# Writing out the loop over the graph ticks of a graph-attention and expert kernel

### What does this kernel compute?

```python
h = layernorm(x)                                   # 32 x 256 x 256
s = leaky_relu(h @ w_src [:, None] + h @ w_dst [None, :] + b, 0.2)
s = where(adj + eye == 0, -inf, s)
x = x + softmax(s) @ h                             # per graph
t = layernorm(x)                                   # 8192 tokens
w, idx = top_k(t @ Wg + bg, 2); w = softmax(w)
y_e = silu(t @ W1[e] + b1[e]) @ W2[e] + b2[e]      # 256 -> 1024 -> 256
x = x + sum over the two chosen experts of w * y_e
```

### What was edited?

`ticks` writes all 46 ticks out for every engine. The loop is gone, and with it the register that held the graph's number in ticks 16 to 31: semaphore values, addresses and buffer numbers of these ticks are constants. The order of the instructions on each engine is the same.

```diff
         def ticks(eng, tick):
-            for k in range(2 * U):
-                tick(At(U, k // U, k % U))
-            with eng.Fori(2, GRAPHS // U) as m:
-                for k in range(U):
-                    tick(At(U, m, k))
-            for k in range(GRAPHS, STAGES):
+            for k in range(STAGES):
                 tick(At(U, k // U, k % U))
```

### What does the profiler show before the change?

One profiled execution on the slowest core, in us unless ns is written; L12 is line 12 of the kernel. 1 busy time (PEld: TensorE's weight loads), 2 busy tenths in 40 slices (PEclk: granted clock), 3 DMA queues, 4 the chain that ended last, 5 costly groups with the idle time before them and its releaser, 6 DMA issues.

```text
span 1106.5 us, 31171 instructions
## 1 busy us (share of the span) xinstructions
PE 987.8 (89%) x8241; PEld 855.4 (77%) x8258; DVE 652.6 (59%) x1788; ACT 508.3 (46%) x1123; POOL 466.0 (42%) x496
## 2 busy tenths in 40 slices
PE   4898998896119989999999999999999999999993
PEld 3777776775108878888888888888888888888883
DVE  4798998986707774554554545545455454554551
ACT  2687776775315653343343433434334344343340
POOL 3336777778851333333333333333333333333332
PEclk9899998997559999999999999999999999999997
DMA  5444555534565853433333333333433433333332
GB/s 188 159 128 126 187 161 169 160 122 154 189 203 154 193 121 45 57 53 50 51 53 48 52 53 43 53 52 48 53 54 45 57 53 43 54 44 55 53 37 26
DMA packets 161604, 100.77 MB, mean 91 GB/s; under 512 B 101840, under 2 KB 155280, under 8 KB 161424
## 3 DMA queue, kind: packets, MB, share of 16 engines
q1 hardware_dynamic: 134960, 64.50, 23.6%
q0 software_dynamic: 26592, 35.67, 18.9%
HBM read 34.95 MB, written 46.57 MB: 74 GB/s over the span
## 4 chain that ended last, share of the span: by engine, by line
PE 68%; DVE 10%; issue 9%; POOL 6%; ACT 3%; DMA 2%; ACTq 1%; DVEq 1%; SPq 0%; POOLq 0%; another core or an unknown queue 0%
PE o_ps L1267 32%; PE bank L1247 28%; POOL expert_rows L538 5%; PE o_ps L1138 3%; PE bank L1152 2%; DVE row_region L1074 1%; PE bank L1164 1%; DMA out_dram<-yout,place_tok 1%; DVE row_region L1072 1%; DVE ysum L1084 1%; PE bank L1198 1%; DVE row_region L869 1%; ACT W L661 1%; DVE stat L761 1%; ACT act L693 1%
## 5 line engine op out<-in xcount | busy, mean ns | idle before, releaser
L1247 PE MATMUL bank<-xT,W 128*128 128x256 f16 x3408 | 386.2, 274 | 43.5 <-DMA xT<-expert_rows 40.9
L1247 PEld LDWEIGHTS bank<-xT,W 128*128 x3408 | 333.9, 98 | 84.7 <-issue 44.4
L1267 PE MATMUL o_ps<-W,row_region 128*128 x3408 | 383.8, 273 | 4.4 <-issue 0.9
L566 POOL DMA_INDIRECT out_dram<-yout,place_tok x142 | 239.4, 1686 | 331.1 <-DMA out_dram<-yout,place_tok 246.2
L1267 PEld LDWEIGHTS o_ps<-W,row_region 128*128 128x128 f16 x3408 | 330.5, 98 | 51.8 <-issue 13.8
L693 ACT ACTIVATE act<-bank,b1T 128x256 f32<-128x256 f32 x568 | 232.3, 470 | 89.7 <-DVE row_region L1074 46.2
L705 ACT ACTIVATE yout<-ysum,place_w 128x256 f32<-128x256 f32 x142 | 64.4, 500 | 364.9 <-DVE ysum L1084 299.7
L1072 DVE CAST row_region<-act 128x512 f16<-128x512 f32 x284 | 122.8, 432 | 164.1 <-ACT act L693 163.3
L1074 DVE TENSOR_TENSOR row_region<-act,row_region 128x512 f16<-128x512 f32 x284 | 196.7, 693 | 9.8
L1084 DVE SCALAR_TENSOR_TENSOR ysum<-o_ps,b_sb 128x512 f32<-128x512 f32 x71 | 49.0, 691 | 181.1 <-PE o_ps L1267 179.8
L538 POOL DMA_INDIRECT expert_rows<-row_region,slot x128 | 137.8, 1077 | 41.4 <-issue 37.1
(11 more groups left out here) (131 smaller groups left out, 727.3 us busy)
## 6 DMA issues: line engine op xcount, KB each, us to landing
stage<-in_L_ffn_W_dram SPq DMA_DIRECT2D x16, 1024.0 KB, 5.8
W<-in_x_dram SPq DMA_DIRECT2D x32, 256.0 KB, 3.0
W<-in_adj_dram SPq DMA_DIRECT2D x32, 256.0 KB, 4.2
out_dram<-W SPq DMA_DIRECT2D x16, 256.0 KB, 3.2
out_dram<-x SPq DMA_DIRECT2D x16, 256.0 KB, 3.2
expert_rows<-template SPq DMA_DIRECT2D x9, 260.0 KB, 2.6
out_dram<-yout,place_tok POOLq DMA_INDIRECT x142, 4.1
expert_rows<-row_region,slot POOLq DMA_INDIRECT x128, 3.7
```

Source lines behind the costliest of these rows:

```text
L566: nc.gpsimd.indirect_dma_start(out, bass.IndirectOffsetOnAxis(ap=place_tok[v.slot(2)][:, s:s + 1], axis=0), yout[v.slot(2)][:, s, :], None ...
L1247: ins = mm(h_ps[j][:, f % 2, :], W[:, bass.ds(e * (4 * HALF) + at, P)], xT[t.slot(2)][:, k, :], start=(n == 0), stop=(n == 5))
L1267: ins = mm(y_ps[t.slot(2)][:, s, :], src[:, f, s * P:(s + 1) * P], W[:, bass.ds(e * (4 * HALF) + at, H)], start=(n == 0), stop=(n == 3 * F ...
```

### How fast was the old version?

| what | value |
|---|---|
| median of 3 runs | 1109.71 us (1105.45 to 1116.74) |
| the profiled execution's own time | 1108.34 us |
| its span | 1106.5 us, 31171 instructions |
| TensorE (PE) busy | 987.8 us, 89% of the span |
| VectorE (DVE) busy | 652.6 us, 59% |
| ScalarE (ACT) busy | 508.3 us, 46% |
| GpSimd (POOL) busy | 466.0 us, 42% |
| 180 to 210 us (graph part) | PE 27.53, DVE 26.60, ACT 21.86, POOL 23.20 of 30 us busy |
| 300 to 330 us (end of the graph part) | PE 0.95, DVE 5.53, ACT 3.40, POOL 18.65 of 30 us busy |
| 450 to 480 us (expert part) | PE 29.74, DVE 16.20, ACT 11.76, POOL 9.94 of 30 us busy |

### Faster or slower?

Run time went down by 0.51%.

| | before | after |
|---|---|---|
| median of 20 runs | 1111.31 us (1105.45 to 1116.74) | 1105.45 us (1101.5 to 1110.7) |
| ratio to before | | 0.9949, 95% interval 0.9932 to 0.9967 |
| span of the profiled execution | 1106.5 us, 31171 instructions | 1103.7 us, 30586 instructions |

The ratio is worth 5.7 us (0.0051 x 1111.31), with 3.7 to 7.6 us in the interval. The two profiled executions are single ones and lie only 2.8 us apart: in them the graph part, up to the first product of the expert part, ends 4.47 us sooner, and the expert part, which is the same program, takes 777.45 us before (1106.5 - 329.05) and 779.12 after (1103.7 - 324.58).

What follows compares the result with a forecast made beforehand. GpSimd's 128 scatters were taken to end the graph part, with the expert part waiting for them. Gains of 0.47 + 1.86 = 2.33 us, rounded to 2.5, gave 1109.7 - 2.5 = 1107.2 us, within 1101 to 1113.

Steps and rivals of the forecast that it cites:

- about 2.2 us go at VectorE's jump: VectorE's first instruction of tick 24: 2.37 us idle, 0.2 us otherwise usual, so about 2.2 us go.
- GpSimd gains 0.47 us at its own jump: GpSimd ahead of the scatter at 171.13: 0.65 us falls to an ordinary tick's 0.18, so 0.47 us go.
- 0.87 and 0.99 at two waits behind VectorE: GpSimd's waits behind the jump for VectorE's places: 1.05 and 1.17 us fall to about 0.18 each, 1.86 us together.
- loop entry and exit round this up from 2.33 to 2.5 us: The summed gain of 2.33 us was rounded to 2.5 us with the loop's entry and exit.
- the sum: GpSimd's predicted gain: 0.47 us at its jump plus 1.86 us at two waits, 2.33 us.
- the named ones: GpSimd's two waits behind the jump for places VectorE computes, 1.05 and 1.17 us, predicted to fall to about 0.18 each.
- VectorE's rate would be the same in written-out ticks: Elsewhere than at the jump and waits, GpSimd's and VectorE's rates were expected unchanged in written-out ticks; no gain counted.
- a straight program that has to be fetched while it runs: Rival: GpSimd or VectorE loses 0.3 us in each of 16 ticks, 4.8 us, giving 1112.0 us; no separate chance given.
- the range: Predicted time within 1101 to 1113 us; chance 0.90 of within 1%, 0.05 each of faster or slower by over 1%.
- the expert part slid: Expert part behind GpSimd's scatters: not touched, so it should only slide with the graph part's end.

### Why was the prediction right in its direction and short in its size?

The change made the kernel faster by 5.7 us (ratio 0.9949, interval 0.9932 to 0.9967). The main cause is VectorE's loop: with the loop left on VectorE alone the kernel took 1111.55 us, as before (ratio 1.0006), and with VectorE alone written out 1106.08 us (0.9958). In the trace that loop leaves two marks: a pause of 2.37 us at the jump back, and 134.85 us of busy time for ticks 12 to 30 where written-out code needs 132.68. What the first costs is shown, what the second costs in time is not.

- That about 2.2 us go at VectorE's jump was right: between the first reductions of ticks 23 and 24 the kernel after needs 2.23 us less (the register work of that tick included).
- That GpSimd gains 0.47 us at its own jump and 0.87 and 0.99 at two waits behind VectorE was right: 0.65, 1.05 and 1.17 us all fell to 0.17.
- That loop entry and exit round this up from 2.33 to 2.5 us was short. GpSimd gained 0.20 us at the entry, 0.39 at the exit (0.56 to 0.17), and 0.39 at a third wait in tick 34 (1.13 to 0.74), which the sum had left out. For this one the profile names no releaser, but the scatter starts 0.81 us after VectorE's last step for the places, as the first of the named ones does after 0.83. From the first scatter of graph 0 to that of graph 31 it gained 3.28 us.
- The step that failed is that VectorE's rate would be the same in written-out ticks, so that its pause alone counted. VectorE alone written out gained 4.7 us, of which the pause is 2.2. And VectorE works differently: 2.17 us less busy time for the same work, and in all five kernels run with register values on VectorE the busy time is 1.8 to 3.1 us above that of the five run without. No wait shows it: it is for the most part lost overlap of neighbouring instructions, spread over ticks 16 to 30 (0.28 us less after the change in tick 16, 0.19 in tick 17). In tick 23 alone it shows as time: 6.68 to 6.85 us in three kernels with register values and no pause, 6.60 or 6.61 in four without. Over all the ticks its price is not shown: ticks 16 to 22 and 24 to 30 each took 0.7 us less after the change, but ticks 16 to 22 of one and the same program differed by 1.0 us between two executions (54.63 and 55.59).
- The two profiled executions show 3.8 us behind the changed code. The rest of the 5.7 us between the medians cannot be placed in them.
- That the slower way would be a straight program that has to be fetched while it runs did not come about. The queues of code moved 54 packets in the execution after and 52 before, but after the change no pause without a cause over 0.3 us is found on VectorE between ticks 16 and 34.

The time lay inside the range, and the expert part slid, as was said, to within 1.7 us between the two profiles (777.45 and 779.12). That 1107.2 us came within 1.8 us of the measured 1105.45 is in part luck: it was taken off 1109.7 us, the median of three runs, and that of 20 is 1111.31. The predicted gain of 2.5 us was less than half of the measured one and under its interval's 3.7 us.

That the jump's pause is a fetch of code rests on three findings: one packet of the instruction queue lies in it; with a hint on the jump both the pause and the packet were gone there, and one of each stood after the loop (2.08 us); and jumps over two instructions cost 0.36 us a turn. From VectorE's jump to the next turn's first step it is 3.4 us, of which 2.2 were lost. The other four engines needed 0.2 to 0.3 us for theirs, TensorE with a longer body too (803 instructions in a turn, VectorE 457). So GpSimd's 0.47 us are no wait like VectorE's, and the length of a body alone does not tell who has to wait.

Two things stay open. How the time splits between pause and register work: with VectorE's register values but no jump the kernel took 1107.34 us (0.9975, interval 0.9955 to 0.9995), about half the gain, but that kernel also loads its loop's bound, and the written-out kernel with only such loads, on four engines, came to 0.9973 (0.9947 to 1.0) too. And why the three kernels with these loads on three or four engines run the untouched expert part some 3 us longer (780.60 to 781.54 us in single profiles, the other seven 775.78 to 779.12).

### What carries over to other kernels?

An engine loop on the engine that sets the pace can cost more than its idle time shows: here once at the jump back, 2.2 us, and over ticks 16 to 30 in overlap that register values ahead of the waits take away (2.1 us more busy time), at a price in time that these runs leave open. Written out on that engine alone, with the others left in their loops, the kernel kept most of the gain (4.7 of 5.7 us). To see whether an engine stands at its jump, compare the start of the jump with that of the next turn's first register step; the length of the body did not tell here (803 instructions on TensorE went round in 0.3 us, 457 on VectorE in 3.4). Look for the second cost in the busy time of the same instructions in looped and written-out stretches, since no list of waits shows it, and before a difference of ticks is put down to it, look how far executions of one program differ there. And count every wait downstream that the pacing engine's lead shortens, not the nearest two.

### What did the runs show of the hardware?

A hint at the top of every turn that names the jump back gave nothing with two turns (ratio 0.9999): it saved 2.1 us of idle time at the jump taken, and 2.08 us of idle time came up after the last turn, in which it named a jump that was not taken.

The near jumps were cheap: 0.36 us for a whole turn of an empty loop, where VectorE's jump to the top of its long body took 3.4 us to the next step and cost 2.2. The 16 compare-and-branches of this loop last 50 to 72 ns in the trace, and the rest of a turn is a semaphore step (21 ns), a register step (40 to 52 ns) and the time between them.

Executions in which TensorE's granted clock was low in tick 26 took 1.3 to 1.9 us more for that tick, nearly as much as the 2.2 us of the jump. In the kernel before, the stretch from 190.88 to 194.41 us, shortly after TensorE had waited 1.67 us (to 189.99), and the stretch ahead of it:

```profile
187.00:190.80 3.80, 2.13 (x19) 1.80 (x18) 3.61 (x18) 1.09 (x3) 2.24 (x3) 1.00 0.15 39
190.88:194.41 3.53, 3.53 (x11) 2.83 (x11) 2.88 (x11) 2.05 (x5) 2.98 (x4) 0.54 0.99 312
```

The granted clock is 1.00 in the first and 0.54 in the second. Eight attention products take 3.53 us in the second, against 1.98 at a granted clock of 1.00 (at 182.46 us); VectorE then waited 1.77 us for TensorE ahead of tick 27, where the kernel after waited 0.34. The kernel after has such stretches in other ticks: 0.51 from 179.90 to 183.30 us and 0.50 from 217.50 to 220.80. Of the ten profiled executions six have a mean granted clock of 0.79 or 0.80 in tick 26, which takes 8.24 to 8.42 us, with 1.41 to 1.98 us of VectorE's waiting ahead of tick 27; in four it is 1.00, and the tick takes 6.56 to 6.96 us, with 0.17 to 0.34. Such stretches may be a reason why single executions of one kernel lie up to 13 us apart, and why the two profiles differ by 2.8 us where the medians differ by 5.9, but no run shows it. They may also be a part of the change's gain: behind VectorE's pause TensorE waited 2.15 us (to 173.14), and from 174.20 to 177.40 us it then ran at a granted clock of 0.50, while the kernel after ran at 1.00 through the same tick (166.83 to 176.09 us). That tick itself was not longer before (8.56 us, 9.26 after), and no run prices this. Nor is it shown that the pause brings the lower clock: with the hint, where the pause was gone, the clock was 0.51 in the same tick (176.10 to 179.50 us).
